# Attention of the second batch, one sum and ten weight transposes, moved in a fused two-layer kernel

**Profiler page.** One profiled execution on the slowest core, in us unless ns is written; L12 is line 12 of the kernel. 1 busy time (PEld: TensorE's weight loads), 2 busy tenths in 40 slices (PEclk: granted clock), 3 DMA queues, 4 the chain that ended last, 5 costly groups with the idle time before them and its releaser, 6 DMA issues.

```text
span 174.1 us, 2708 instructions
## 1 busy us (share of the span) xinstructions
PE 159.2 (91%) x883; PEld 129.4 (74%) x884; DVE 131.3 (75%) x321; ACT 102.0 (59%) x286; POOL 62.1 (36%) x74
## 2 busy tenths in 40 slices
PE   6999899999999998999999999999999999759860
PEld 6687787768876865788878877678888978638850
DVE  2567878995595797995797679878955469878893
ACT  2357688767949619666665549997524360048230
POOL 3224578568076988060000162020070210305200
PEclk9999999999999999999999999999999999999985
DMA  5698317613866520200002511010120000000004
GB/s 155 217 295 303 138 40 262 197 52 134 200 236 230 176 108 23 58 2 2 0 2 74 141 34 60 0 60 4 62 42 18 0 4 0 2 0 4 0 0 120
DMA packets 8408, 15.04 MB, mean 86 GB/s; under 512 B 1559, under 2 KB 3767, under 8 KB 8138
## 3 DMA queue, kind: packets, MB, share of 16 engines
q1 hardware_dynamic: 7962, 14.64, 26.1%
q10 hardware_dynamic: 432, 0.23, 0.5%
HBM read 14.29 MB, written 0.57 MB: 85 GB/s over the span
## 4 chain that ended last, share of the span: by engine, by line
PE 50%; DVE 25%; ACT 9%; DMA 6%; issue 4%; POOL 3%; SPq 1%; ACTq 0%; POOLq 0%
PE ps L726 45%; DVE hlo L1321 5%; PE ps L723 5%; DMA raw<-in_experts 4%; ACT hhi L635 3%; DVE xn L1141 2%; DVE hmx L1451 2%; DVE stats L1131 1%; DVE kvo L1494 1%; DMA xs<-in_x 1%; POOL rstd L361 1%; ACT raw L505 1%; ACT xn L493 1%; DVE dif L1216 1%; DVE ytmp L1246 1%
## 5 line engine op out<-in xcount | busy, mean ns | idle before, releaser
L1321 DVE SCALAR_TENSOR_TENSOR hlo<-ps,hhi 128x512 fp32r<-128x512 f32 x64 | 43.8, 686 | 24.8 <-ACT hhi L635 24.5
L635 ACT ACTIVATE hhi<-ps 128x512 fp32r<-128x512 f32 x64 | 37.9, 598 | 31.1 <-PE ps L726 30.9
L726 PE MATMUL ps<-xhi,w1hi 128*128 128x512 f32 x64 | 30.3, 473 | 0.9 <-DVE hlo L1321 0.7
L726 PE MATMUL ps<-hhi,w2hi 128*128 128x512 f32 x64 | 25.4, 396 | 0.6 <-DVE hlo L1321 0.5
L726 PE MATMUL ps<-hlo,w2hi 128*128 128x512 f32 x64 | 25.4, 396 | 0.0
L726 PE MATMUL ps<-hhi,w2lo 128*128 128x512 f32 x64 | 25.3, 395 | 0.0
L726 PE MATMUL ps<-xhi,w1lo 128*128 128x512 f32 x64 | 25.2, 394 | 0.0
L726 PE MATMUL ps<-xlo,w1hi 128*128 128x512 f32 x64 | 25.1, 392 | 0.0
L361 POOL TENSOR_TENSOR rstd<-ve,mhalf 128x2 f32<-128x2 f32 (+1 forms) x12 | 8.8, 735 | 42.6 <-DVE ve L1136 42.6
L726 PE MATMUL ps<-ident 128*128 128x64 f32 x126 | 16.9, 285 | 2.1 <-POOL ident L387 1.7
L726 PEld LDWEIGHTS ps<-ident 128*128 128x128 f32 x126 | 16.5, 205 | 2.8 <-POOL ident L387 1.7
(11 more groups left out here) (189 smaller groups left out, 295.2 us busy)
## 6 DMA issues: line engine op xcount, KB each, us to landing
raw<-in_experts SPq DMA_DIRECT2D x8, 512.0 KB, 5.3
G<-gates_dram SPq DMA_DIRECT2D x16, 256.0 KB, 3.4
w1r<-in_experts SPq DMA_DIRECT2D x8, 256.0 KB, 4.2
l1w<-in_l1w SPq DMA_DIRECT2D x2, 1024.0 KB, 8.8
l1w<-in_ffnw SPq DMA_DIRECT2D x1, 560.0 KB, 3.3
early_sb<-in_early SPq DMA_DIRECT2D x1, 333.0 KB, 3.2
xs<-in_x SPq DMA_DIRECT2D x2, 128.0 KB, 2.6
out<-xs SPq DMA_DIRECT2D x2, 128.0 KB, 1.8
```

Of the source, the lines that this page charges most:

```text
L635: eng.activation(hhi[:, n % 4, :], ps[:, UPB[n % 3], :], ACT.Relu).then_inc(s["hi_ready"], 1)
L726: return eng.matmul(dst, lhsT, rhs, start=start, stop=stop)
L1321: eng.scalar_tensor_tensor(hlo[:, n % 4, :], ps[:, UPB[n % 3], :], 0.0, hhi[:, n % 4, :].bitcast(F32), ALU.max, ALU.subtract).then_inc(s[" ...
```

**Starting point.**

- median of 3 runs: 176.32 us (176.22 to 178.48)
- profiled execution, its own time: 175.86 us
- span of its trace, first to last instruction: 174.1 us
- TensorE busy: 159.2 us (91%)
- VectorE busy: 131.3 us (75%)
- ScalarE busy: 102.0 us (59%)
- GpSimd busy: 62.1 us (36%)
- mean granted TensorE clock: 0.984

**Computes.**

```python
x = x + tanh(g_xattn[0]) * L0_xattn(layernorm(x), ctx)      # two-headed differential attention
x = x + tanh(g_ffn[0])   * L0_ffn(layernorm(x))             # 8 experts, top-p gates:
#   h = relu(x @ W1[e] + b1[e]);  y = h @ W2[e] + b2[e];  sum over e of gate[e] * y
x = x + tanh(g_xattn[1]) * L1_xattn(layernorm(x), ctx)      # 16 heads, padding mask and causal mask
#   the causal mask lets only the last 128 rows of a batch see the context;
#   the other rows get the mean of the values
x = x + tanh(g_ffn[1])   * L1_ffn(layernorm(x))             # fake-quantised:
#   xq = round(x / s) * s, s from the largest |x| of the whole tensor; weights by rows the same
#   h = quant(silu(xq @ wg.T) * (xq @ wu.T));  out = h @ wd.T
```

**Patch.** Four things. On the second batch's attention: the second group of transposes of its probabilities goes from tile 58 to 57, the copies from 59 to 58, `attend1(1)` from 61 to 59; on VectorE the product of expert 13 goes from 60 to 59, `residual3(1)` and the statistics from 62 to 59, the normalisation of tiles 0 and 1 from behind the loop to 61. The sum of expert 14 into `acc` goes from VectorE to GpSimd, and the reduction of `xn[0:4]` stands ahead of the last product instead of behind it. The FFN weights' transposes go from tiles 36, 37 and 39 to behind the transposes of `xn[0:4]` after the loop, ScalarE's copies of them behind the loop too; `wd` takes bank 2 (`WDB`) instead of 6, the filler there is three calls instead of seven, and the waits follow: the banks must have been read by the two adds into `xs` (`xb_ready` 1 and 2), `context_rows` waits for the last `vo_evac`, tile 41 no longer for `sd_evac`, and the gate matmuls wait for `sd_evac`.

```diff
--- before.py
+++ after.py
@@ -257,7 +257,7 @@
         SCB = [7, 6, 3]
         VOU = [(b, j0, nj) for b in range(B) for j0, nj in ((0, 4), (4, 4), (8, 2))]
         GUB = 2
-        XMB, HMB = 5, 0
+        XMB, HMB, WDB = 5, 0, 2
         HQ_DVE, HQ_POOL = 0, 4
 
         def prep_copies(unit, copy):
@@ -447,6 +447,7 @@
             for k in range(E + 3, 2 * E - 2):
                 add_y(k)
             inv_root(10, 0, 2)
+            add_y(2 * E - 2)
             inv_root(11, 4, 6)
             inv_root(12, 6, 8)
 
@@ -563,10 +564,10 @@
 
             def wd_evac():
                 eng.wait_ge(s["wq_ready"], 1)
-                eng.activation(wdT[:, 0:2, :].rearrange("p t d -> p (t d)"), ps[:, SIDE[0], 0:2 * P], ACT.Copy, bias=-MAGIC)
-                eng.activation(wdT[0:ILAST, 2, :], ps[0:ILAST, SIDE[0], 2 * P:3 * P], ACT.Copy, bias=-MAGIC).then_inc(
+                eng.activation(wdT[:, 0:2, :].rearrange("p t d -> p (t d)"), ps[:, WDB, 0:2 * P], ACT.Copy, bias=-MAGIC)
+                eng.activation(wdT[0:ILAST, 2, :], ps[0:ILAST, WDB, 2 * P:3 * P], ACT.Copy, bias=-MAGIC).then_inc(
                     s["wq_evac"], 1)
-                eng.activation(sdg[:], ps[:, SIDE[0], 3 * P:4 * P], ACT.Copy, scale=gth[:, 3:4]).then_inc(s["sd_evac"], 1)
+                eng.activation(sdg[:], ps[:, WDB, 3 * P:4 * P], ACT.Copy, scale=gth[:, 3:4]).then_inc(s["sd_evac"], 1)
 
             def exps1(b, h0, h1):
                 for h in range(h0, h1):
@@ -672,10 +673,6 @@
                     vo_evac((30, 31, 32, 33, 35, 36).index(n))
                 if n == 36:
                     gates_evac(1)
-                if n in (37, 38):
-                    wgu_evac(n - 37)
-                if n == 40:
-                    wd_evac()
                 if n == 41:
                     row_evac()
                 if n == 42:
@@ -687,10 +684,13 @@
                     exps1(1, (0, 3, 7, 11)[n - 47], (3, 7, 11, 16)[n - 47])
                 if n == 55:
                     probs_evac(0)
-                if n == 59:
+                if n == 58:
                     probs_evac(1)
 
             eng.activation(hmxr[:], gth[:, 0:1], ACT.Silu)
+            wgu_evac(0)
+            wgu_evac(1)
+            wd_evac()
             eng.wait_ge(s["sxi_ready"], 1)
             eng.activation(xq[1], ps[:, 1, :], ACT.Copy, scale=sxi[:], bias=MAGIC).then_inc(s["qf_a"], 1)
 
@@ -858,22 +858,22 @@
 
             def wgu_transposed(n):
                 eng.wait_ge(s["wqf_ready"], 1)
-                eng.wait_ge(s["vo_evac"], len(VOU) - 1 + n)
+                eng.wait_ge(s["xb_ready"], 1)
                 for t in range(IT):
                     c = n * IT + t
                     last = tr(ps[:, SIDE[n], t * P:(t + 1) * P], wqf[:, c * D:(c + 1) * D])
                 last.then_inc(s["wgu_ready"], 1)
 
             def wd_transposed():
-                eng.wait_ge(s["wgu_evac"], 1)
+                eng.wait_ge(s["xb_ready"], 2)
                 for t in range(IT):
                     w = P if t < 2 else ILAST
-                    tr(ps[0:w, SIDE[0], t * P:(t + 1) * P], wqf[:, 6 * D + t * P:6 * D + t * P + w])
-                spread(ps[:, SIDE[0], 3 * P:4 * P], wsc[:, 6:7]).then_inc(s["wq_ready"], 1)
+                    tr(ps[0:w, WDB, t * P:(t + 1) * P], wqf[:, 6 * D + t * P:6 * D + t * P + w])
+                spread(ps[:, WDB, 3 * P:4 * P], wsc[:, 6:7]).then_inc(s["wq_ready"], 1)
 
             def context_rows():
                 eng.wait_ge(s["usum_ready"], B)
-                eng.wait_ge(s["wgu_evac"], 2)
+                eng.wait_ge(s["vo_evac"], len(VOU))
                 for b in range(B):
                     last = spread(ps[:, SIDE[1], b * P:(b + 1) * P], usum[:, b:b + 1])
                 last.then_inc(s["u_ready"], 1)
@@ -1023,10 +1023,6 @@
                     logits(1)
                 if n == 35:
                     gates_transposed(1)
-                if n in (36, 37):
-                    wgu_transposed(n - 36)
-                if n == 39:
-                    wd_transposed()
                 if n == 40:
                     context_rows()
                 if n == 37:
@@ -1037,7 +1033,6 @@
                     last.then_inc(s["acct_ready"], 1)
                 if n == 41:
                     eng.wait_ge(s["xn_ready"], 7)
-                    eng.wait_ge(s["sd_evac"], 1)
                     for t in range(2):
                         last = tr(ps[:, SIDE[0], t * P:(t + 1) * P], xn[:, t, :])
                     last.then_inc(s["x1t_ready"], 1)
@@ -1048,9 +1043,9 @@
                 if n == 56:
                     attend1(0, 0, NB)
                     transposed_probs(1, 0)
-                if n == 58:
+                if n == 57:
                     transposed_probs(1, 1)
-                if n == 61:
+                if n == 59:
                     attend1(1, 0, NB)
             for n in range(TILES - LAG, TILES):
                 down(n)
@@ -1073,7 +1068,10 @@
                     tr(ps[:, t // HTILE, (t % HTILE) * P:(t % HTILE + 1) * P], xn[:, t, :])
 
             normalised_transposes(1, 0, 4)
-            keep_running(7, 1)
+            wgu_transposed(0)
+            wgu_transposed(1)
+            wd_transposed()
+            keep_running(3, 1)
             normalised_transposes(2, 4, 6)
             eng.wait_ge(s["xmx_ready"], 1)
             spread(ps[:, XMB, 0:P], xmx[:, 0:1])
@@ -1085,6 +1083,7 @@
             spread(ps[:, XMB, 2 * P:3 * P], xmx[:, 2:3]).then_inc(s["xmxa_ready"], 1)
             keep_running(8, 4)
             eng.wait_ge(s["wgu_evac"], 2)
+            eng.wait_ge(s["sd_evac"], 1)
             for u in range(2 * IT):
                 half, it = divmod(u, IT)
                 rows = P if it < 2 else ILAST
@@ -1387,8 +1386,8 @@
                     eng.wait_ge(s["mask_ready"], 1)
                 if 43 <= n <= 48:
                     masked((n - 43) // 3, (n - 43) % 3)
-                if n in (43, 47, 51, 56, 60):
-                    gated(E + 1 + (43, 47, 51, 56, 60).index(n))
+                if n in (43, 47, 51, 56, 59):
+                    gated(E + 1 + (43, 47, 51, 56, 59).index(n))
                 if n in (50, 51):
                     normalised_probs(0, n - 50)
                 if n in (52, 53):
@@ -1401,18 +1400,19 @@
                     residual3(0)
                 if n == 57:
                     normalise(9, 2, 4)
-                if n == 62:
+                if n == 59:
                     residual3(1)
                     eng.wait_ge(s["x3_ready"], B)
                     norm_stats(0, 2)
+                if n == 61:
+                    normalise(10, 0, 2).then_inc(s["xq_ready"], 1)
+                if n == 62:
                     gated(2 * E - 2)
 
-            add_y(2 * E - 2)
-            normalise(10, 0, 2).then_inc(s["xq_ready"], 1)
-            gated(2 * E - 1)
             eng.wait_ge(s["xq_ready"], 1)
             eng.tensor_reduce(xmx[:, 0:1], xn[:, 0:4, :], mybir.AxisListType.XY, ALU.max, apply_absolute_value=True).then_inc(
                 s["xmx_ready"], 1)
+            gated(2 * E - 1)
             eng.wait_ge(s["row_added"], 3)
             for i, t0 in enumerate((4, 6)):
                 eng.wait_ge(s["acct_ready"], 2 + i)
```

**Estimate beforehand.** TensorE's own work was taken to bound the kernel up to the last `down`, VectorE after it. Terms -1.24 - 0.61 - 0.10 + 0 = -1.95 us took the median 176.32 to 174.4 us; 8-in-10 range 173.4 to 175.8.

**Outcome.** Faster: a run takes 1.3% less time than it did.

The changed kernel takes 173.75 us (median of 4 runs, 173.28 to 173.96) against 176.27 us before (176.21 to 178.48): ratio 0.9871, 95% interval 0.983 to 0.9912. It is 1.3% faster, within the 2% that count as no change here, and inside the predicted range of 173.4 to 175.8. The profiled execution took 173.72 us over a span of 172.0; before it was 175.86 over 174.1. So 2.14 us are gone between the two profiles, where the sum had 1.95. Of the 88 executions with a clock on record whose weights' transposes stand in their old place (before, e2, e3), 22 had a mean granted clock of 0.959 or less, and none of the 56 with the transposes moved and filler kept; the ratios leave the slowest executions out.

What follows compares the result with a forecast made beforehand.

Steps and rivals of the forecast that it cites:

- The bound: From the second half's gates (tile 35) to the last `down`, TensorE's own work sets the time; afterwards the chain goes to VectorE.
- the one stall: At the last `down` (tile 63), TensorE waits because `hlo` is late; the stall is 0.77 us.
- Part 1: Tiles 36, 37 and 39: ten transposes or spreads leave TensorE's full stretch, 1.24 us less.
- Part 2: Last tiles: the second batch's attention ends two tiles sooner, 0.61 us less (0.77 stall gone, 0.16 paid).
- the price: At `attend1(1)`, following ScalarE's copies by one tile instead of two costs TensorE 0.16 us.
- Part 3: End of loop: expert 14's sum on GpSimd and the reduction ahead of the last product, 0.10 us less.
- Part 4: Behind the loop: the moved transposes fit TensorE's gap in exchange for four filler calls, cost 0.
- The forecast's own range: The whole kernel's time, 173.7 to 174.9 us, said to come from the bounds of the second and third parts.
- (a): In the tail, TensorE's clock falls with less filler: 1.8 to 4.3 us lost, say 177.4 us; chance 0.13.
- (b): Tiles 39 to 52: another engine is as late as TensorE, so the 1.24 is not gained; 175.6 us, chance 0.12.
- (c): At the seam, a new wait for `attend1(1)` or GpSimd's add brings the stall back; 175.1 us, chance 0.10.
- (d): Last tiles: free hand-over, add starting at once, shorter VectorE queue; 173.6 us or less, chance 0.05.

Runs made afterwards that it cites:

- e2: The kernel before with only the second batch's attention, residual, statistics and normalisation moved to earlier tiles; 175.21 us, ratio 0.9951.
- e3: The kernel before with only expert 14's sum on GpSimd and the reduction of `xn` ahead of the last product; 178.09 us, ratio 1.0019.
- e1: The kernel before with only the FFN weights' transposes moved behind the loop; 174.50 us, ratio 0.9897.
- e4: The changed kernel with `attend1(1)` and `residual3(1)` with its statistics one tile later, at 60; 173.46 us, ratio 0.9871.
- e8: The changed kernel with expert 14's sum back on VectorE and the reduction of `xn` behind the last product; 173.99 us, ratio 0.9895.
- e6: The changed kernel with all filler calls behind the loop taken out; 175.15 us, ratio 0.997.
- e5: The changed kernel with every filler call behind the loop replaced by transposes of the same length; 173.62 us, ratio 0.9888.

**Why the prediction was right.**

**The bound.** Right. But for the one stall, TensorE's own work was the time up to the last `down`; parts 1 and 2 moved its end by what they took off its stream and out of the stall.

**Part 1.** Forecast 1.24, measured 1.28 alone (e1). The later steps moved up with TensorE. Of SP's loads of the gates' rows, which I had expected to stay put, only the first two did (4.2 and 4.6 us after the gates' transposes); the last moved up with the rest, from 39.15 to 37.89. They made nobody late: TensorE shows no wait between tile 35 and the last `down`.

**Part 2.** Forecast 0.61 (0.77 less 0.16), measured 0.65 alone (e2). The stall went whole, and the price measured by itself is 0.14 (e4). The estimate from the first batch's rows, where the same hand-over already stood one tile apart, was good to 0.02.

**Part 3.** Forecast 0.10, measured 0.02 at the first `xs` add and 0.00 at the scale (e8 against the changed kernel). The step that failed is the reading that the `xs` add "could have begun about 146.3 to 146.4". In the changed kernel, where VectorE waits for nothing else, it starts 0.73 after the first of the eight matmuls (143.59 to 144.32); before it was 0.75 (145.73 to 146.48). The reduction that stood ahead of it ended just as TensorE was done, so it cost next to nothing. I had also priced the move to GpSimd by its length alone: 1.27 against the slack. That it can hold VectorE's normalisation was not in the sum, though the row at 30.40 us shows it. In the changed kernel the two don't meet, since part 2 had moved the normalisation up two tiles; so parts 2 and 3 go together without loss, and part 3 alone does not.

**Part 4.** Forecast 0, measured 0: from the `xs` add to the scale it is 6.21 before and 6.22 after. The idle time of TensorE there took the ten instructions.

**The sum and the time.** Forecast 1.95, measured 1.90 from the gates on. The predicted 174.4 is 0.65 above the median of 173.75: the sum went against the median of before, and 0.62 of the 2.52 between the medians is not the change by the distances. Between the two profiles 0.24 lies ahead of tile 35; for the medians the cause stays open. So the sum was right to 0.05. The rest of the 0.65 has no cause shown, and that the median stayed inside the range is in part luck. The forecast's own range, 173.7 to 174.9, does not follow from the bounds it names: with part 2 between 0.77 gained and 0.16 lost and part 3 between 0.2 and 0, the sum gives 174.1 to 175.2, and the median lies below that.

**The rivals.** (a), the clock: it stayed at 1.00 up to the last matmuls, as before. That such a fall can happen, e6 shows with no filler at all (1.13 us), and e3's profile with all seven calls in place, at 152 us: from the first `xs` add to the last sum it is 27.66 us there against 24.42 before, 3.24 more, inside the 1.8 to 4.3 that I had priced. So such a fall can come with the calls still there that the change takes out. e5 shows that transposes hold the clock. (b), part 1 does not arrive: refuted by e1. (c), a new wait at the seam: the hand-over's 0.14 is all; GpSimd's sum was 0.6 us ahead of need. (d), more than forecast: not from the causes I named.

**What to carry to other kernels.**

Find the engine whose stream is full up to a seam and the same engine's gaps behind it, and move work over the seam: here each instruction counted whole on one side and nothing on the other. When the same hand-over already stands elsewhere in the kernel at the distance that is planned, its rows give the price. Before work goes to another engine, look in the trace for what that engine's like instructions already do to their neighbours. To measure 1% where the start varies by more, take distances inside each trace from an event ahead of the change.

**What the runs showed that was not expected.**

- GpSimd's sum of 128x512 held VectorE's normalisation (128x128 float32, SBUF to SBUF) until it ended: 0.92 and 0.80 us instead of 0.34, each ending 0.09 us after the sum; a GpSimd product of the same size did the same at 30 us (1.32). `hlo` (one operand in PSUM) and the reduction beside the same sum took their usual 0.69 and 0.68.
- Float32 transposes in the filler's place kept the granted clock at 1.00 as well as matmuls did, at equal TensorE time (2.00 us busy from 148 to 150 with either); without them it fell to 0.50.
- The start of the kernel varies by 2.45 us between executions of the same program (first `hhi` at 24.79 in one profile and 27.24 in another). In the later one TensorE's view has a wait for the load of the second layer's weights, which the earlier doesn't show, and behind it the granted clock was at 0.53 from 14.9 to 18.5 us; whether the two make up the whole difference is not shown:

```profile
PE ps L726 <- DMA l1w<-in_l1w: 1.0, 1, 1.0
```
